# GpSimd's gathers and scatters beside the expert blocks, each pair or each one behind TensorE's turn of a block

## The chip, the core and the metric

One core of a Trainium2 chip. The metric is the time of one execution on the device in microseconds (us), median of the runs. The engines go by the profile's names: PE is TensorE, DVE VectorE, ACT ScalarE, POOL GpSimd, SP SyncE. Each has its own stream of instructions, and they meet at semaphores and, at a stage's end, at a barrier.

## What is computed

Two transformer layers over 4 sequences of 1024 tokens of width 128, float32. Each layer is an attention and a feed-forward part with 8 experts, of which every token uses 2. Cut to the part that the change touches:

```python
x = x + ga * attention(h)                       # layer 0: windowed, layer 1: full
h = layernorm(x) * (1 + cb) + sb
gate = softmax(h @ Wg.T + bg)                   # 8 experts
tp, ti = top_k(gate, 2)
hid = gelu(einsum('td,efd->tef', h, W1) + b1)   # F = 512 in layer 0, 256 in layer 1
out = einsum('tef,edf->ted', hid, W2) + b2
x = x + gb * sum of the two chosen experts' out, weighted by tp
```

In layer 1 the feed-forward part is preceded by a causal attention of its own. The norms, gates and residuals around them are left out here.

## The kernel before

Only the rows of the chosen experts are computed. A router gives each of a token's two choices a slot in a table `moe_rows` in device memory, sorted by expert and padded to blocks of 256 rows. POOL **scatters** normalised tokens to their slots by indirect DMAs of 128 rows each (`scatter`, `scatter_one`), the blocks are computed, and POOL **gathers** each token's two result rows back, again 128 rows (64 KB) an indirect DMA. Tokens are treated in halves of 2048 (batches 0 and 1, then 2 and 3), so a half is 32 scatters, 23 blocks and 32 gathers.

`block_stage` runs the 23 blocks of one half, and is called four times: moe0b and moe0c for the halves of layer 0, moe1b and moe1c for those of layer 1. In step j PE does `turn(j+1)` (L1619, transposes the next block's 256 tokens, and counts `turned` up by one), `hidden(j)` (L1630) and `out_rows(j-1)` (L1640); DVE copies the turned tokens (L1687, `xT`) and the results (L1697 or L1699, `y`); ACT issues the store of block j-3 (L1660) and does the GELUs of block j (L1672); SP issues the loads of tokens (L1602) and weights (L1606), six blocks ahead, and at the end waits for the stores. DVE adds the attention's residual in blocks 17 to 20 (L1709, L1711).

Beside the blocks the stage runs a second job, given as the object `beside`, whose methods add work to each engine's step j:

- moe0b, `RouteBeside`: routes batch 3; POOL does two deviations of norms, then the 32 scatters of the second half (L1546).
- moe0c, `GatherBeside` "moe0h": 32 gathers of the first half (L1243). They form four chunks of eight. ACT multiplies a chunk's first rows by their weights (L1279) behind the GELUs of the block that PRODUCTS names, DVE sums, gates and adds it (L1254, L1259, L1261) in the block that SUMS names. The sums feed the norm n1a: statistics on DVE, a deviation on POOL (L147), and the normalised rows, odd tiles on DVE (L166) and even ones on ACT, in blocks of their own. Last, `clear_operands` runs POOL's memsets of the next attention's operands, two sets of five (`set_up`, L2014).
- moe1b, `ScatterBeside`: 32 scatters of the second half (L1535).
- moe1c, `GatherBeside` "moe1h": 32 gathers without a norm; `store_first` then stores the four chunks.

Each engine runs its stream in program order, so an instruction that waits holds all behind it on that engine. POOL's stream in a block stage begins with one wait, `pool.wait_ge(x_in[3], 16)`, for the fourth block's tokens; afterwards its transfers go one after the other. The stage ends when all engines have reached a barrier, each through a drain (L1588), and SP has seen the last store.

Of the kernel before, what the change touches and what calls it, by code (L numbers as in the profile page):

```python
# [1094 lines left out]
class RouteBeside:  # L1095
# [92 lines left out]
    def gpsimd(self, pool):  # L1188

        M, N1, N2, b = self.M, self.N1, self.N2, self.B_  # L1190
        N1.deviation(pool, b)
        N2.deviation(pool, b)
        for k in (b - 1, b):
            for n in range(2 * TPB):
                M.scatter_one(pool, N2, k, n)
        M.wait_scattered(pool, B)


class ScatterBeside:
# [17 lines left out]
    def gpsimd(self, pool):  # L1217
        for b in range(HB, B):
            self.M.scatter(pool, self.N, b, 0, TPB)
        self.M.wait_scattered(pool, B)  # L1220


class GatherBeside:
# [3 lines left out]
    PRODUCTS = {3: 0, 5: 1, 9: 2, 11: 3}  # L1227
    SUMS = {4: 0, 6: 1, 10: 2, 12: 3}

    def __init__(self, nc, K, name, M, layer, N=None, last=None):  # L1230
        self.nc, self.K, self.name, self.M, self.layer, self.N, self.last = nc, K, name, M, layer, N, last
# [7 lines left out]
    def gather(self, first, last):  # L1239

        for n in range(first, last):
            t, c = divmod(n, 2)
            self.nc.gpsimd.indirect_dma_start(  # L1243
                self.yg[:, t, c, :], None, self.K.moe_rows,
                bass.IndirectOffsetOnAxis(ap=self.M.slot[:, c, t:t + 1], axis=0)).then_inc(self.got[t // CPT], 16)

    def vector(self, dve, j):
# [14 lines left out]
        if self.N is not None:  # L1262
            if j in (7, 13):
                b = (7, 13).index(j)
                dve.wait_ge(self.added, 2 * b + 2)
                self.N.statistics(dve, b)
            if j in (9, 15):
                self.N.normalised_odd(dve, (9, 15).index(j))
# [4 lines left out]
    def scalar(self, act, j):  # L1273
# [7 lines left out]
        if self.N is not None and j in (10, 16):  # L1281
            self.N.normalised_even(act, (10, 16).index(j))

    def gpsimd(self, pool):

        self.gather(0, 3 * TPB)
        if self.N is not None:
            self.N.deviation(pool, 0)
        self.gather(3 * TPB, 4 * TPB)
# [275 lines left out]
def block_stage(nc, K, name, M, gelu, layer, part, beside):  # L1565
# [7 lines left out]
    with ExitStack() as st:  # L1573
# [14 lines left out]
        with nc.Block() as block:  # L1588
            @block.gpsimd
            def _(pool):  # L1590
                pool.wait_ge(x_in[3], 16)
                beside.gpsimd(pool)
# [379 lines left out]
def full_attention_stage(nc, K, A, wo, M):  # L1972
# [7 lines left out]
    with ExitStack() as st:  # L1980
# [38 lines left out]
        def clear_operands(pool, beside):  # L2019
            set_up(pool, 0)  # L2020
            beside.N.deviation(pool, 1)
            set_up(pool, 1)

        with ExitStack() as s1:
            N = Norm(nc, K, "n1a", K.x, K.nat, s1)
            beside = GatherBeside(nc, K, "moe0h", M, 0, N, clear_operands)
# [547 lines left out]
def build(nc, A, out):  # L2574
    with ExitStack() as ctx:
# [30 lines left out]
        with ExitStack() as st:  # L2606
# [14 lines left out]
            block_stage(nc, K, "moe1c", M, ACT.Gelu_apprx_tanh, 1, 1, GatherBeside(nc, K, "moe1h", M, 1, None, store_first))  # L2621
# [69 lines left out]
```

## Time and profile before

| | us |
|---|---|
| median of 3 runs | 2008.08 |
| lowest, highest | 2006.59, 2008.4 |
| profiled execution | 2014.06 |
| its span, first to last instruction | 2012.2 |
| busy in the span: PE, DVE, ACT, POOL | 1631.7, 1356.8, 1157.1, 548.9 |
| mean granted clock of PE | 0.893 |

Stages in the trace of that execution, by their block turns: moe0b from 627 to 731, moe0c from 737 to 844, moe1b from 1827 to 1881, moe1c from 1886 to 1962. The shares over the span are means of stages with different limits, so the rows below are read by stage. In a timeline row the first number is the start in us from the span's start, the second the duration, and the bracket tells how long the engine sat idle before it and what ended that.

### The profile page before, as it was taken

The page shows a single profiled execution, that of the slowest core. Times are in us where ns is not written, and L with a number is a line of the kernel's source. Part 1 is how long each engine was busy: PE and PEld are TensorE (multiplying, and loading weights), DVE is VectorE, ACT ScalarE, POOL GpSimd, SP SyncE. Part 2 cuts the span into 40 slices and gives each one's busy share as a digit, 9 for nine tenths or more (in the row PEclk, how much of TensorE's full clock was granted, in tenths as well). Part 3 has the DMA queues.
Part 4 walks back from the last instruction along what each step waited for, and adds up shares of the span by engine and source line. Part 5 has one row for each costly group of instructions (what it writes and reads, how often), then busy time and mean ns, then how long its engine had stood idle before and what let it go on. Part 6 is the DMA issues. An engine that isn't in the chain of part 4 may idle for free. (4 is left out here: it accounts for less than half of the span.)

```text
span 2012.2 us, 34676 instructions
## 1 busy us (share of the span) xinstructions
PE 1631.7 (81%) x11792; PEld 964.6 (48%) x11792; DVE 1356.8 (67%) x3356; ACT 1157.1 (58%) x3025; POOL 548.9 (27%) x624
## 2 busy tenths in 40 slices
PE   7799999999997979747999999999999734436670
PEld 3377877877776868621222222222222234425660
DVE  4655566657654425388999999999999187762452
ACT  3366676766664435352888888888888633112230
POOL 2133332322642347351001001001000020155436
PEclk8799999999998989875999999999999966657895
DMA  5122211111114657251010100000000000016662
GB/s 175 26 64 67 62 47 31 31 31 32 48 46 156 214 190 238 94 159 44 18 27 18 27 18 26 18 26 18 27 18 3 1 0 4 3 33 214 193 188 63
DMA packets 89450, 135.91 MB, mean 68 GB/s; under 512 B 18836, under 2 KB 59540, under 8 KB 89276
## 3 DMA queue, kind: packets, MB, share of 16 engines
q1 hardware_dynamic: 65676, 97.77, 16.6%
q0 software_dynamic: 10352, 23.87, 3.9%
q10 hardware_dynamic: 13248, 12.06, 1.8%
q8 instruction: 95, 1.56, 0.3%
q14 instruction: 79, 0.65, 0.1%
HBM read 82.24 MB, written 35.28 MB: 58 GB/s over the span
## 5 line engine op out<-in xcount | busy, mean ns | idle before, releaser
L2270 DVE TENSOR_REDUCE q_max<-s_ps 128x1 f32<-128x1024 f32 x512 | 598.3, 1219 | 13.8 <-PE s_ps L2161 6.3
L2251 ACT ACTIVATE probs<-s_ps 128x512 f32<-128x512 f32 x1024 | 535.5, 602 | 124.3 <-PE s_ps L2182 124.2
L2161 PE MATMUL s_ps<-k_stack,q_stack 64*128 64x512 bf16 x1024 | 351.3, 396 | 16.9 <-PEq L98 8.6
L2182 PE MATMUL s_ps<-q_stack,k_stack 64*128 64x512 bf16 x1024 | 319.4, 384 | 20.3 <-ACT probs L2251 15.9
L2196 PE MATMUL o_ps<-probs,v_aug 128*32 128x512 f32 x2048 | 273.6, 606 | 0.7 <-ACT probs L2251 0.7
L2182 PEld LDWEIGHTS s_ps<-q_stack,k_stack 64*128 64x128 bf16 x1024 | 78.4, 94 | 334.3 <-ACT probs L2251 282.5
L1060 POOL TENSOR_TENSOR probs<-probs,p_rsum 128x512 f32<-128x512 f32 x128 | 132.9, 1039 | 332.8 <-DVE p_rsum L1037 332.3
L938 ACT ACTIVATE probs<-s_biased,s_min 128x128 f32<-128x128 f32 (+1 forms) x512 | 197.7, 391 | 40.1 <-DVE s_min L1031 38.7
L803 PE MATMUL score_ps<-k_pad,q_bd 128*128 128x128 f32 x1024 | 146.3, 286 | 0.0
L1031 DVE CUSTOM_DVE_ANT_0 s_biased<-score_ps,nbias 128x128 f32<-128x128 f32 (+1 forms) x512 | 115.8, 282 | 40.5 <-PE score_ps L803 39.2
L1786 POOL CAST neg_max_parts<-neg_max 16x128 bf16<-16x128 f32 x32 | 9.1, 283 | 474.4 <-DVE neg_max L2278 474.4
L2161 PEld LDWEIGHTS s_ps<-k_stack,q_stack 64*128 64x128 bf16 x1024 | 77.3, 94 | 113.1 <-DVE q_max L2270 104.1
L803 PEld LDWEIGHTS score_ps<-k_pad,q_bd 128*128 128x128 f32 x1024 | 125.7, 193 | 7.4 <-issue 1.0
L961 DVE TENSOR_SCALAR q_bd<-proj_ps,qscale 64x512 f32<-64x512 f32 x64 | 48.4, 757 | 108.3 <-PE proj_ps L783 105.2
L1043 DVE COPY probsT<-probsT_ps 128x512 f32<-128x512 f32 x128 | 86.6, 677 | 35.1 <-PE probsT_ps L814 34.5
L938 ACT ACTIVATION_READ_ACCUMULATOR probs<-s_biased,s_min 128x1 f32 x512 | 98.1, 192 | 0.0
L888 ACT ACTIVATE q_bd<-proj_ps,qscale 64x512 f32<-64x512 f32 x64 | 43.7, 683 | 83.9 <-PE proj_ps L783 83.9
L814 PE MATMUL probsT_ps<-ident,probs 128*128 128x128 f32 x512 | 78.0, 275 | 3.9 <-POOL probs L1060 3.9
L829 PE MATMUL o_ps<-probsT,v_shift 128*64 128x64 f32 x1024 | 73.5, 235 | 9.1 <-ACT oT L946 8.9
L814 PEld LDWEIGHTS probsT_ps<-ident,probs 128*128 128x128 f32 x512 | 62.1, 142 | 36.8 <-issue 31.6
L1546 POOL DMA_INDIRECT moe_rows<-hk,moe_slot x64 | 66.0, 1031 | 48.4 <-DVE moe_slot L1521 33.4
L1535 POOL DMA_INDIRECT moe_rows<-n1d_hat,moe_slot x64 | 63.1, 985 | 56.6 <-DVE moe_slot L1521 23.8
(352 smaller groups left out, 2913.2 us busy)
## 6 DMA issues: line engine op xcount, KB each, us to landing
moe0b_wblock<-in_L_ffn_blocks SPq DMA_DIRECT2D x23, 578.0 KB, 4.2
moe0c_wblock<-in_L_ffn_blocks SPq DMA_DIRECT2D x23, 578.0 KB, 4.4
v_shift<-v_tiles SPq DMA_DIRECT2D x32, 256.0 KB, 3.1
v_shift<-v_tiles SPq DMA_DIRECT2D x32, 224.0 KB, 3.6
qk_parts_dram<-qk_parts SPq DMA_DIRECT2D x16, 384.0 KB, 2.6
q_stack<-qk_parts_dram SPq DMA_DIRECT2D x192, 32.0 KB
k_stack<-qk_parts_dram SPq DMA_DIRECT2D x192, 32.0 KB
moe_rows<-zero_rows POOLq DMA_DIRECT2D x23, 256.0 KB, 2.3
```

The source lines that it names most:

```text
L803: m = nc.tensor.matmul(sp_[g % 2][:, i, :], qbd[:, h % 2, j, :], kk[:, h % 2, BLK * j:BLK * j + P], start=True, stop=True)
L814: m = nc.tensor.transpose(tp[:, i, :], pr[:, k % 3, i, :], K.ident[:])
L829: m = nc.tensor.matmul(op[a * BLK:(a + 1) * BLK, i, :], src[:, a * HD0:(a + 1) * HD0], pt[:, k % 2, i, a * BLK:(a + 1) * BLK], start=True, ...
L938: r = nc.scalar.activation(pr[:, g % 3, i, own], sb_[:, g % 2, i, own], ACT.Exp, scale=-1.0, bias=mn[:, g % 4, i:i + 1], accum_out=sm[:, g ...
L1031: q = v.tensor_tensor_reduce(sb_[:, g % 2, i, own], sp_[g % 2][:, i, own], nbias[:, h % PAIRS, own], 1.0, 3e38, ALU.add, ALU.min, mn[:, g ...
L1043: v.tensor_copy(pt[:, k % 2], tp[:]).then_inc(pt_out, 1)
L1060: nc.gpsimd.tensor_tensor(pb, pb, bc(ri[:, g % 4, :], 2, P), ALU.mult).then_inc(normed, 1)
L2161: mm = nc.tensor.matmul(s1[u % 2][:, c * CH:(c + 1) * CH], qs[head_rows(m), quad % 4, j, qt * P:(qt + 1) * P], ks[head_rows(m), quad % 4, ...
L2182: nc.tensor.matmul(bank_of("exp", 4 * k + pos)[:], ks[head_rows(m), quad % 4, j, kt * P:(kt + 1) * P], qs[head_rows(m), quad % 4, j, half ...
L2196: m = nc.tensor.matmul(op[32 * h:32 * h + 32, :], va[:, quad % 2, kt, h, :], pr[:, k % 2, h, :], start=(kt == 0), stop=(kt == TPB - 1))
L2251: nc.scalar.activation(pr[:, k % 2, HEADS[pos], :], bank_of("exp", n)[:], ACT.Exp).then_inc(sm["exp"], 1)
L2270: v.tensor_reduce(mx[:, h % 4, col:col + 1], s1[u % 2][:], AX.X, ALU.max).then_inc(sm["maxed"], 1)
```

## The change

POOL's one wait at the head of a block stage goes. In its place `block_begun(j)` waits until PE has turned j blocks (`turned` at least j, at most 23, the number of blocks), and each job calls it between its transfers:

- `RouteBeside`: ahead of each pair of scatters, with j from 12 to 19 for batch 2, and from 20 on for batch 3, so that the last five pairs all have j = 23;
- `ScatterBeside`: ahead of each scatter n, with j = n + 1, so that scatters 22 to 31 all have j = 23;
- `GatherBeside`: ahead of each pair of gathers p, with j = p + 1 (`per_block` is 2 in both uses).

The combining steps are worked out from the pairs: products behind blocks 6, 10, 14, 18 in place of 3, 5, 9, 11, sums in blocks 7, 11, 15, 19 in place of 4, 6, 10, 12. The norm's statistics go from blocks 7 and 13 to 12 and 20, its normalised rows from 9 and 15 (odd) and 10 and 16 (even) to 15 and 22, and 16 and 22. In `clear_operands` the second deviation goes ahead of the first set of memsets.

```diff
--- before.py
+++ after.py
@@ -1185,13 +1185,15 @@
             a.copy(M.tot[:, b % 2, :, 1:],
                    self.counts[:, TPB * E:2 * TPB * E].rearrange("p (t e) -> p e t", e=E)).then_inc(M.counted, 1)
 
-    def gpsimd(self, pool):
+    def gpsimd(self, pool, block_begun):
 
         M, N1, N2, b = self.M, self.N1, self.N2, self.B_
         N1.deviation(pool, b)
         N2.deviation(pool, b)
         for k in (b - 1, b):
             for n in range(2 * TPB):
+                if n % 2 == 0:
+                    block_begun(12 + (k - b + 1) * TPB + n // 2)
                 M.scatter_one(pool, N2, k, n)
         M.wait_scattered(pool, B)
 
@@ -1214,9 +1216,10 @@
     def scalar(self, act, j):
         pass
 
-    def gpsimd(self, pool):
-        for b in range(HB, B):
-            self.M.scatter(pool, self.N, b, 0, TPB)
+    def gpsimd(self, pool, block_begun):
+        for n in range(4 * TPB):
+            block_begun(n + 1)
+            self.M.scatter_one(pool, self.N, HB + n // (2 * TPB), n % (2 * TPB))
         self.M.wait_scattered(pool, B)
 
 
@@ -1224,10 +1227,11 @@
 
 
 
-    PRODUCTS = {3: 0, 5: 1, 9: 2, 11: 3}
-    SUMS = {4: 0, 6: 1, 10: 2, 12: 3}
-
-    def __init__(self, nc, K, name, M, layer, N=None, last=None):
+    def __init__(self, nc, K, name, M, layer, per_block, N=None, last=None):
+        self.per_block = per_block
+        steps = [(c + 1) * 2 * CPT // per_block + 2 for c in range(2 * HB)]
+        self.PRODUCTS = {min(j, NBK - 1): c for c, j in enumerate(steps)}
+        self.SUMS = {min(j + 1, NBK): c for c, j in enumerate(steps)}
         self.nc, self.K, self.name, self.M, self.layer, self.N, self.last = nc, K, name, M, layer, N, last
 
     def buffers(self, st):
@@ -1236,10 +1240,12 @@
         (self.first, self.summed, self.gated, self.added, *self.got) = K.sems(
             st, name, "first", "summed", "gated", "added", *(f"gathered{c}" for c in range(2 * HB)))
 
-    def gather(self, first, last):
+    def gather(self, first, last, block_begun):
 
         for n in range(first, last):
             t, c = divmod(n, 2)
+            if n % self.per_block == 0:
+                block_begun(1 + n // self.per_block)
             self.nc.gpsimd.indirect_dma_start(
                 self.yg[:, t, c, :], None, self.K.moe_rows,
                 bass.IndirectOffsetOnAxis(ap=self.M.slot[:, c, t:t + 1], axis=0)).then_inc(self.got[t // CPT], 16)
@@ -1260,12 +1266,12 @@
             dve.wait_ge(self.gated, c + 1)
             v.tensor_tensor(K.x[:, ts, :], K.x[:, ts, :], yg[:, ts, 0, :], ALU.add).then_inc(self.added, 1)
         if self.N is not None:
-            if j in (7, 13):
-                b = (7, 13).index(j)
+            if j in (12, 20):
+                b = (12, 20).index(j)
                 dve.wait_ge(self.added, 2 * b + 2)
                 self.N.statistics(dve, b)
-            if j in (9, 15):
-                self.N.normalised_odd(dve, (9, 15).index(j))
+            if j in (15, 22):
+                self.N.normalised_odd(dve, (15, 22).index(j))
 
     def tensor(self, pe, j):
         pass
@@ -1278,15 +1284,15 @@
             for t in range(c * CPT, (c + 1) * CPT):
                 self.nc.scalar.activation(self.yg[:, t, 0, :], self.yg[:, t, 0, :], ACT.Copy,
                                           scale=self.M.weight[:, 0, t:t + 1]).then_inc(self.first, 1)
-        if self.N is not None and j in (10, 16):
-            self.N.normalised_even(act, (10, 16).index(j))
-
-    def gpsimd(self, pool):
-
-        self.gather(0, 3 * TPB)
+        if self.N is not None and j in (16, 22):
+            self.N.normalised_even(act, (16, 22).index(j))
+
+    def gpsimd(self, pool, block_begun):
+
+        self.gather(0, 3 * TPB, block_begun)
         if self.N is not None:
             self.N.deviation(pool, 0)
-        self.gather(3 * TPB, 4 * TPB)
+        self.gather(3 * TPB, 4 * TPB, block_begun)
         self.last(pool, self)
 
 
@@ -1588,8 +1594,7 @@
         with nc.Block() as block:
             @block.gpsimd
             def _(pool):
-                pool.wait_ge(x_in[3], 16)
-                beside.gpsimd(pool)
+                beside.gpsimd(pool, lambda j: pool.wait_ge(turned, min(j, NBK)))
 
             @block.sync
             def _(sp):
@@ -2017,13 +2022,13 @@
         sm = dict(zip(ATT_SEMS, K.sems(st, "att1", *ATT_SEMS)))
 
         def clear_operands(pool, beside):
+            beside.N.deviation(pool, 1)
             set_up(pool, 0)
-            beside.N.deviation(pool, 1)
             set_up(pool, 1)
 
         with ExitStack() as s1:
             N = Norm(nc, K, "n1a", K.x, K.nat, s1)
-            beside = GatherBeside(nc, K, "moe0h", M, 0, N, clear_operands)
+            beside = GatherBeside(nc, K, "moe0h", M, 0, 2, N, clear_operands)
             block_stage(nc, K, "moe0c", M, ACT.Gelu, 0, 1, beside)
             gather_qkv_stage(nc, K, A, M, N, v_nat, parts,
                              lambda sp, quad: load(sp, sm[f"loaded{quad}"], quad, 0, quad))
@@ -2618,7 +2623,7 @@
                     store_chunk(pool, K, out, c, stored)
                 pool.wait_ge(stored, 16 * NCH // 2)
 
-            block_stage(nc, K, "moe1c", M, ACT.Gelu_apprx_tanh, 1, 1, GatherBeside(nc, K, "moe1h", M, 1, None, store_first))
+            block_stage(nc, K, "moe1c", M, ACT.Gelu_apprx_tanh, 1, 1, GatherBeside(nc, K, "moe1h", M, 1, 2, None, store_first))
             gather_stage(nc, K, "moe1g", M, 1, out)
 
 
```

POOL's stream near the end of moe0c, before (`moe0h_yg` holds the gathered rows; `n1a_rstd` is a deviation, the fills are the two `set_up`s):

```order
L1243 DMA moe0h_yg<-moe_rows,moe_slot 128x128 x8
L2014 MEMSET q_stack 128x2048
L2014 MEMSET k_stack 32x4096 x2
L2014 MEMSET v_aug 128x1024
L2014 MEMSET v_aug 128x32
L147 TENSOR_TENSOR n1a_rstd<-n1a_ve,neghalf 128x8
L2014 MEMSET q_stack 128x2048
L2014 MEMSET k_stack 32x4096 x2
L2014 MEMSET v_aug 128x1024
L2014 MEMSET v_aug 128x32
```

and now:

```order
L1249 DMA moe0h_yg<-moe_rows,moe_slot 128x128 x8
L147 TENSOR_TENSOR n1a_rstd<-n1a_ve,neghalf 128x8
L2019 MEMSET q_stack 128x2048
L2019 MEMSET k_stack 32x4096 x2
L2019 MEMSET v_aug 128x1024
L2019 MEMSET v_aug 128x32
L2019 MEMSET q_stack 128x2048
L2019 MEMSET k_stack 32x4096 x2
L2019 MEMSET v_aug 128x1024
L2019 MEMSET v_aug 128x32
```

The second deviation, which waits for DVE's statistics, now stands ahead of both sets of memsets instead of between them.

ACT's stream early in moe1c, before (`moe1c_hid` are GELUs, two a block; `moe1h_yg` the products of a chunk; `moe_rows<-moe1c_y` the store of a block):

```order
L1672 ACTIVATE moe1c_hid<-moe1c_hps 128x256 x6
L1660 DMA moe_rows<-moe1c_y 128x256
L1672 ACTIVATE moe1c_hid<-moe1c_hps 128x256 x2
L1279 ACTIVATE moe1h_yg<-moe1h_yg,moe_weight 128x128 x4
L1660 DMA moe_rows<-moe1c_y 128x256
L1672 ACTIVATE moe1c_hid<-moe1c_hps 128x256 x2
L1660 DMA moe_rows<-moe1c_y 128x256
L1672 ACTIVATE moe1c_hid<-moe1c_hps 128x256 x2
L1279 ACTIVATE moe1h_yg<-moe1h_yg,moe_weight 128x128 x4
```

and now:

```order
L1677 ACTIVATE moe1c_hid<-moe1c_hps 128x256 x6
L1665 DMA moe_rows<-moe1c_y 128x256
L1677 ACTIVATE moe1c_hid<-moe1c_hps 128x256 x2
L1665 DMA moe_rows<-moe1c_y 128x256
L1677 ACTIVATE moe1c_hid<-moe1c_hps 128x256 x2
L1665 DMA moe_rows<-moe1c_y 128x256
L1677 ACTIVATE moe1c_hid<-moe1c_hps 128x256 x2
L1665 DMA moe_rows<-moe1c_y 128x256
L1677 ACTIVATE moe1c_hid<-moe1c_hps 128x256 x2
L1285 ACTIVATE moe1h_yg<-moe1h_yg,moe_weight 128x128 x4
L1665 DMA moe_rows<-moe1c_y 128x256
```

The products of the first chunk stand behind the GELUs of block 6 instead of block 3; the second chunk's, behind block 5 above, now come behind block 10, past the rows shown. The scatters of moe0b and moe1b stand in the same order as before; what changes there are the waits ahead of them.

## Rows read from the trace of the kernel before

**Rows 1.** Waits of moe0c (730 to 845): us in total, times, longest

```profile
ACT moe0h_yg L1279 <- DMA moe0h_yg<-moe_rows,moe_slot: 13.8, 3, 7.2
```

**Rows 2.** Timelines, moe1c: start, us, engine, line, what [idle before <-releaser]

```profile
1891.64 0.98 POOL L1243 DMA_INDIRECT moe1h_yg<-moe_rows,moe_slot  x1 [17.82 <-DVE moe1c_xT L1687]
...
1903.78 0.40 ACT L1279 ACTIVATE moe1h_yg<-moe1h_yg,moe_weight 128x128 f32<-128x128 f32 x1 [7.31 <-DMA moe1h_yg<-moe_rows,moe_slot]
```

**Rows 3.** Timeline of PE, moe0c: turns 1, 9, 10, 18, 19 and 23

```profile
737.39 0.69 PE L1619 MATMUL moe0c_xps<-ident,moe0c_xin 128*128 128x128 f32 x2 [9.31 <-DMA moe0c_xin<-moe_rows]
...
766.99 0.38 PE L1619 MATMUL moe0c_xps<-ident,moe0c_xin 128*128 128x128 f32 x2
...
776.43 0.38 PE L1619 MATMUL moe0c_xps<-ident,moe0c_xin 128*128 128x128 f32 x2
...
806.38 0.38 PE L1619 MATMUL moe0c_xps<-ident,moe0c_xin 128*128 128x128 f32 x2
...
813.33 0.66 PE L1619 MATMUL moe0c_xps<-ident,moe0c_xin 128*128 128x128 f32 x2 [3.05 <-DVE moe0c_xT L1687]
...
829.66 0.38 PE L1619 MATMUL moe0c_xps<-ident,moe0c_xin 128*128 128x128 f32 x2
```

**Rows 4.** Timeline of DVE, moe0c, and a residual's product in moe1c

```profile
806.58 0.42 DVE L1697 TENSOR_TENSOR moe0c_y<-moe0c_yps,moe0c_wblock 128x256 f32<-128x256 f32 x1 [2.86 <-PE moe0c_yps L1640]
...
807.00 5.74 DVE L166 TENSOR_SCALAR nat<-x,n1a_mv,n1a_rstd 128x128 f32<-128x128 f32 x4
...
1946.94 0.68 DVE L1709 TENSOR_TENSOR moe1c_gx<-nat,mod_rows 128x512 f32<-128x512 f32 x1
```

**Rows 5.** Timeline of POOL, moe0c: the norm's two deviations and the last memsets

```profile
779.44 1.68 POOL L147 TENSOR_TENSOR n1a_rstd<-n1a_ve,neghalf 128x8 f32<-128x8 f32 x1 [4.27 <-DVE n1a_ve L142]
...
802.00 1.67 POOL L147 TENSOR_TENSOR n1a_rstd<-n1a_ve,neghalf 128x8 f32<-128x8 f32 x1 [0.24 <-DVE n1a_ve L142]
...
812.64 1.20 POOL L2014 MEMSET v_aug<- 128x1024 f32 x2
```

**Rows 6.** POOL's barrier events: moe0b, moe0c, a scatter-only stage, moe1b

```profile
L1588 POOLq EVENT_SEMAPHORE  x2: 17/17/17, 730.7 to 730.7; - x2
...
L1588 POOLq EVENT_SEMAPHORE  x2: 17/17/17, 844.0 to 844.1; - x2
...
L291 POOLq EVENT_SEMAPHORE  x2: 17/17/17, 1823.0 to 1823.1; - x2
...
L1588 POOLq EVENT_SEMAPHORE  x2: 17/17/17, 1881.4 to 1881.5; - x2
```

**Rows 7.** Timeline of POOL, last scatter of the stage ahead of moe1b

```profile
1817.91 0.96 POOL L1535 DMA_INDIRECT moe_rows<-n1d_hat,moe_slot  x1 [0.30 <-issue]
```

**Rows 8.** Timeline of PE: the last turns of moe0b and moe1b

```profile
718.04 0.38 PE L1619 MATMUL moe0b_xps<-ident,moe0b_xin 128*128 128x128 f32 x2
...
1873.05 0.41 PE L1619 MATMUL moe1b_xps<-ident,moe1b_xin 128*128 128x128 f32 x2 [0.28 <-DVE moe1b_xT L1687]
```

**Rows 9.** Windows: busy us (x) PE PEld DVE ACT POOL, PEclk, DMA share, GB/s

```profile
813.00:818.40 5.40, 5.07 (x26) 4.56 (x27) 1.05 (x3) 1.86 (x4) 0.78 (x2) 0.71 0.47 158
1840.00:1873.00 33.00, 32.36 (x228) 30.25 (x227) 17.89 (x39) 12.00 (x32) 25.09 (x26) 1.00 0.92 300
```

**Rows 10.** Timeline of PE, moe1c: turns 1, 4, 12, 13, 14 and 23

```profile
1886.41 0.69 PE L1619 MATMUL moe1c_xps<-ident,moe1c_xin 128*128 128x128 f32 x2 [7.56 <-DMA moe1c_xin<-moe_rows]
...
1892.82 0.38 PE L1619 MATMUL moe1c_xps<-ident,moe1c_xin 128*128 128x128 f32 x2
...
1921.74 0.38 PE L1619 MATMUL moe1c_xps<-ident,moe1c_xin 128*128 128x128 f32 x2
...
1923.72 0.38 PE L1619 MATMUL moe1c_xps<-ident,moe1c_xin 128*128 128x128 f32 x2
...
1927.72 0.41 PE L1619 MATMUL moe1c_xps<-ident,moe1c_xin 128*128 128x128 f32 x2 [0.69 <-DVE moe1c_xT L1687]
...
1953.51 0.41 PE L1619 MATMUL moe1c_xps<-ident,moe1c_xin 128*128 128x128 f32 x2 [0.27 <-DVE moe1c_xT L1687]
```

## The prediction

> **What bounds the kernel now.** The change touches the four stages that run the expert blocks, moe0b, moe0c, moe1b and moe1c, so I read those first: which engine each waits for, and what ends each. The waits of moe0c show ScalarE waiting 13.8 us, 3 times, for gathered rows [rows 1]. In moe1c the first such wait is 7.31 us: the first gather starts at 1891.64, 5.23 us after the first turn (1886.41) because POOL's one wait is for the fourth block's tokens, and ScalarE asks for the chunk after block 3 [rows 2, 10]. ScalarE does its GELUs in order, so a late product stops TensorE's next matmul. Then I read TensorE's turns, one per block. In moe0c a block takes 3.73 us when nothing is late (29.95 us for the eight turns from 776.43 to 806.38), but one interval is 9.44 us (766.99 to 776.43), and the five from 806.38 take 23.28 us instead of 18.65 [rows 3]. The second stall is VectorE's: four normalisations at line 166 take 5.74 us while POOL clears the operands of the next attention, and TensorE waits 3.05 us for the token copy behind them [rows 3, 4].
>
> Last, what ends a stage. Every engine waits for a barrier there, and POOL comes to it through a drain. In the stage with no blocks, where only scatters are left at the end, the last scatter starts at 1817.91 and POOL reaches the barrier at 1823.0: 5.1 us [rows 6, 7]. The last store of a block and POOL's arrival compete for the end of a stage, so a scatter issued late enough goes onto the path.
>
> **The change, part by part.** Times in a stage are counted from its first turn or as a shift of its end.
>
> *Scatters of moe0b.* POOL waits for a turn ahead of each pair. With the pairs numbered from 12 and the wait capped at 23 turns, the last five pairs, ten scatters, may all start only after the last turn. That turn starts at 718.04 and takes about 0.4 [rows 8]. One scatter costs 0.96 us and 0.30 between two [rows 7], so the tenth starts 9 x 1.26 = 11.4 us after the first, at 729.9, and POOL is at the barrier 5.1 us later, at 735.0 instead of 730.7 [rows 6]: 4.3, and 0.2 for the waits themselves: **+4.5**. Bounds: if the 0.30 between two vanished it would be +1.7; with a scatter stretched now and then by VectorE, +5.
>
> *Scatters of moe1b.* One scatter per block here, number n after n+1 turns; n = 22 to 31, ten again, are left after the last turn at 1873.05 [rows 8]. 1873.05 + 0.45 + 11.4 + 5.1 = 1890.0 against 1881.4 [rows 6]: 8.6, and 0.3 for ten waits: **+8.9** (+6 to +9.6 by the same bounds). The price is larger than in moe0b since a block takes 1.98 us here, so TensorE is done sooner after its last turn.
>
> Is there a gain that pays for it? Of the 33.00 us from 1840 to 1873, with scatters running freely and the DMA engines 0.92 busy, TensorE is busy 32.36 at clock 1.00 [rows 9]. So the scatters cost the block loads nothing that TensorE feels. The Trainium skill ("DMA: Bandwidth & Descriptors", section "Queues, rings and completion order") says that a DMA engine goes round its queues packet by packet, by which every indirect transfer held back would quicken a block's load. By the row the quickening is worth at most the 0.64 us that TensorE was idle there, so the sum stays. The same rule speaks against the change at a stage's opening.
>
> *The opening.* The first gathers and scatters now start after the first turn rather than after the fourth block's tokens. A gather moves 64 KB, 0.2 us at the 300 GB/s of that window [rows 9]; two of them ahead of the next load in each stage, partly under waits that are there anyway: **+0.4** over the four stages, 0 to +1 each at most.
>
> *moe0c, TensorE.* The gathers start at once after the first turn and go by pairs, at 3.73 us per pair, and the products wait for blocks 6, 10, 14, 18, two blocks behind their last pair, so both waits of ScalarE should go. The first turn to the last took 829.66 - 737.39 = 92.27 [rows 3]. Off it: 9.44 - 3.73 = 5.71, and 23.28 - 18.65 = 4.63. New: VectorE has 2.86 us left in a block [rows 4]. An add over 128x512 takes 0.68 [rows 4]; the sums of a chunk are two of these and four products of a quarter of the size, which together I put at 1.2 (between one add and two): 2.6. A residual is two adds, 1.4. Block 15 has sums and a normalisation, which without memsets beside it I put at 1.3, as the residual; block 19 has sums and a residual. Each is some 1.2 over. Last turn at 92.27 - 10.34 + 2.4 = 84.3. TensorE gains 7.9.
>
> *moe0c, POOL.* But TensorE no longer ends the stage. The second deviation of the norm now waits for the statistics after block 20, and both sets of memsets stand behind it. Before, the first set ran ahead of it, under the blocks. From the turn at 776.43 with the statistics behind it to the first deviation at 779.44 is 3.0 us [rows 3, 5]; block 20 has a residual in front, 1.4, so the deviation starts 4.4 after the last turn, at 88.7. Deviation and one set took 802.00 to 813.84 (812.64 + 1.20), 11.84, of which 10.2 the set [rows 5]. So 88.7 + 11.84 + 10.2 = 110.7, and the drain, of which the 5.1 us behind a scatter's start are the bound: without the scatter's own 0.96 it is at most 4.1, without its landing I take 2.9. The end is at 113.6. The stage ended 844.0 - 737.4 = 106.6 after its first turn [rows 3, 6]: **+7.0**, although TensorE is 7.9 earlier. With the norm's last normalisation beside memsets at block 22 VectorE ends late too, by some 4.6 as in the old stall, but TensorE's last turn was 14.3 us ahead of the stage's end (829.66 to 844.0), so that side ends at 84.3 + 14.3 + 4.6 = 103.2, still ahead of POOL. Bounds +4.6 (statistics ready two us earlier, no overrun of VectorE) and +8.5.
>
> *moe1c.* Pairs are no hold here: two gathers need 2.52 us, a block 1.98. The gathers run back to back from just after the first turn, some 4.4 us earlier than before, and a chunk of eight lands 3.3 us after its last issue (1891.64 + 7 x 1.26 = 1900.46 against the product at 1903.78 [rows 2]): ready at 12.9, 23, 33 and 43 us, while the products are reached at about 16, 26, 36 and 46. No wait of ScalarE is left. The cost of a chunk without such a wait is nearly what the third chunk pays now: its turn takes 1927.72 - 1923.72 = 4.00 instead of 1.98, +2.0, of which 0.69 is a wait for the token copy behind VectorE's sums [rows 10]. First to fourth turn: 6.41; nineteen turns of 1.98: 37.6; three chunks: 6.0; the fourth meets a residual in the same block: 2.0 + 1.0; the other residuals: 0.7. Sum 53.7 against 1953.51 - 1886.41 = 67.10: -13.4. The fourth pause, near 3 us, should lower TensorE's clock for a while: after the 3.05 us of moe0c the granted clock was 0.71 from 813 to 818.4, part of that stretch at the lower of the two levels, and of the 4.63 us lost there 1.6 were lost after the wait [rows 3, 9]: +1.5. So **-11.9**; bounds -14.5 (no drop, VectorE less late) and -7.4 (a drop at each pause).
>
> **Sum:** 4.5 + 8.9 + 0.4 + 7.0 - 11.9 = +8.9. The profiled execution took 2014.06 (span 2012.2), so it would take 2023.0; it stands 5.98 above the median of the runs, 2008.08, and I put the same shift on the median: **2017.0 us**.
>
> **Rivals.** *The clock drops at every chunk's pause in moe1c.* For it: a pause did it in moe0c, and each chunk here makes TensorE pause for 2.0 us in all. Against: behind the third chunk's pause the turn took 0.41 us, near the 0.38 of an undisturbed one, and not 0.66 as at the lower clock [rows 3, 10]. Three further drops of 1.5 are +4.5, in all +13.4: **2021.5**. The Trainium skill ("TensorE: Matmul & The Clock Gate", Part 1) calls the slow clock the default, which activity lifts; by that rule a pause is charged twice, and this rival is what it would do here.
>
> *The change does not do what it says.* In moe1c the pair wait never binds, and the gathers there open into the block loads; if they land so late that the products wait as much as before, only the gain of moe1c goes: +20.8, **2029**.
>
> *The ends are cheap.* Scatters a little faster at the end, statistics early, moe1c at its best: 3.5 + 4.6 + 8 - 14.5 = +1.6, **2009.7**, no change that can be measured.
>
> *Faster: POOL's tails are covered.* If the other engines did not need POOL at a stage's end until its next work, moe0b and moe1b would cost nothing and moe0c would keep its 7.9: -7.9 - 11.9 + 0.4 = -19.4, **1989**. The three tails together (4.5, 8.9 and, in moe0c, 7.0 + 7.9 = 14.9) come to 28.3, and it decides at 15.4: below that the gain is over 4 us. Against it: in the stage that ends with scatters alone nothing of the 5.1 us was spared [rows 6, 7].
>
> **How the numbers follow.** A measurement of this kernel can tell about 0.2%, 4 us: below 2004.1 is faster, above 2012.1 slower. Forecast 0.60 (slower), clock rival 0.15 (slower), waits stay 0.05 (slower), cheap ends 0.15 (same), covered tails 0.05 (faster). So slower 0.80, same 0.15, faster 0.05. The range runs from the cheap ends to a little past the clock rival, which leaves out the covered tails, the waits and parts of the ends: 2009.5 to 2023.
>
> **What would show it.** In the profile after: ten scatters behind the last turn of moe0b and moe1b, and the barrier 5.1 us after the last; in moe0c no wait of ScalarE for gathers, a last turn about 84 us after the first, and POOL's memsets ending some 26 us after it; in moe1c a first turn to last of about 55 us. If the stage ends stay where they were, or if the turns of moe1b come faster than 1.98, the tails or the load argument are wrong; if ScalarE still waits for gathers, the steps are.

## The result and the profile after

The changed kernel took 2022.83 us (median of 8 runs, 2020.33 to 2025.71), the kernel before in the same comparison 2008.8 (8 runs, 2006.59 to 2013.46): ratio 1.0068, interval 1.0057 to 1.0079, so about 14 us slower. The forecast was 2017.0, slower, with a range of 2009.5 to 2023.0. The profiled execution of the changed kernel took 2023.23, with a span of 2021.4 against 2012.2: 9.2 us more, where the sum said 8.9. Of these 9.2 the four stages below make 7.7; 1.7 lie ahead of moe0b's first turn (629.41 against 627.72), where the change touches nothing.

The time is read by stage. First, what ends each of the four block stages, from the barrier's rows of the profile after (line 1594 now; SP's COMPARE_BRANCH comes when the last store has landed, POOL's when its own work is done, POOL's EVENT_SEMAPHORE releases all):

```profile
L1594 POOLq EVENT_SEMAPHORE  x2: 17/17/17, 737.3 to 737.3; - x2
...
L1594 SPq COMPARE_BRANCH  x1: 41/41/41, 732.1 to 732.1; - x1
...
L1594 POOLq COMPARE_BRANCH  x1: 38/38/38, 734.4 to 734.4; - x1
...
L1594 POOLq EVENT_SEMAPHORE  x2: 17/17/17, 856.6 to 856.7; - x2
...
L1594 SPq COMPARE_BRANCH  x1: 33/33/33, 844.6 to 844.6; - x1
...
L1594 POOLq EVENT_SEMAPHORE  x2: 17/17/17, 1902.5 to 1902.6; - x2
...
L1594 SPq COMPARE_BRANCH  x1: 33/33/33, 1894.4 to 1894.4; - x1
...
L1594 POOLq EVENT_SEMAPHORE  x2: 17/17/17, 1970.9 to 1971.0; - x2
...
L1594 SPq COMPARE_BRANCH  x1: 33/33/33, 1970.7 to 1970.7; - x1
```

In moe0b, moe0c and moe1b SP is ready first, by 5, 12 and 8 us, and everything waits for POOL. Before, these barriers were released at 730.7, 844.0 and 1881.4 [rows 6], and SP's rows stood 0.2 to 0.3 us ahead of that, so the stores ended all three:

```profile
L1588 SPq COMPARE_BRANCH  x1: 41/41/41, 730.4 to 730.4; - x1
...
L1588 SPq COMPARE_BRANCH  x1: 33/33/33, 843.8 to 843.8; - x1
...
L1588 SPq COMPARE_BRANCH  x1: 33/33/33, 1881.2 to 1881.2; - x1
```

Only moe1c, the last of them, still ends with its stores. What POOL is doing meanwhile stands in its timeline (start, duration, what, idle before):

```profile
720.33 1.40 POOL L1552 DMA_INDIRECT moe_rows<-hk,moe_slot  x1 [1.07 <-PE moe0b_xps L1624]
...
732.13 0.96 POOL L1552 DMA_INDIRECT moe_rows<-hk,moe_slot  x1 [0.30 <-issue]
...
831.67 1.66 POOL L147 TENSOR_TENSOR n1a_rstd<-n1a_ve,neghalf 128x8 f32<-128x8 f32 x1 [21.06 <-DVE n1a_ve L142]
833.30 1.79 POOL L2019 MEMSET q_stack<- 128x2048 f32 x1
...
852.55 1.17 POOL L2019 MEMSET v_aug<- 128x1024 f32 x2
...
1886.05 0.96 POOL L1552 DMA_INDIRECT moe_rows<-n1d_hat,moe_slot  x1 [1.19 <-PE moe1b_xps L1624]
...
1897.43 0.96 POOL L1552 DMA_INDIRECT moe_rows<-n1d_hat,moe_slot  x1 [0.31 <-issue]
```

The first pair of rows are the first and the last of the ten scatters behind moe0b's last turn (11.8 us from one to the other), the next three the second deviation of moe0c, the first memset behind it and the last, and the last pair the first and last of the ten scatters of moe1b. These answer to [rows 5, 7]. TensorE's side, for [rows 3, 8, 10]:

```profile
719.67 0.38 PE L1624 MATMUL moe0b_xps<-ident,moe0b_xin 128*128 128x128 f32 x2
...
744.00 0.69 PE L1624 MATMUL moe0c_xps<-ident,moe0c_xin 128*128 128x128 f32 x2 [14.29 <-DMA moe0c_xin<-moe_rows]
...
811.50 0.41 PE L1624 MATMUL moe0c_xps<-ident,moe0c_xin 128*128 128x128 f32 x2 [0.94 <-DVE moe0c_xT L1692]
...
827.77 0.41 PE L1624 MATMUL moe0c_xps<-ident,moe0c_xin 128*128 128x128 f32 x2 [1.16 <-DVE moe0c_xT L1692]
...
1885.36 0.41 PE L1624 MATMUL moe1b_xps<-ident,moe1b_xin 128*128 128x128 f32 x2 [0.28 <-DVE moe1b_xT L1692]
...
1907.63 0.69 PE L1624 MATMUL moe1c_xps<-ident,moe1c_xin 128*128 128x128 f32 x2 [16.47 <-DMA moe1c_xin<-moe_rows]
...
1926.40 0.38 PE L1624 MATMUL moe1c_xps<-ident,moe1c_xin 128*128 128x128 f32 x2
...
1930.12 0.41 PE L1624 MATMUL moe1c_xps<-ident,moe1c_xin 128*128 128x128 f32 x2 [1.59 <-DVE moe1c_xT L1692]
...
1961.09 0.41 PE L1624 MATMUL moe1c_xps<-ident,moe1c_xin 128*128 128x128 f32 x2 [2.78 <-DVE moe1c_xT L1692]
1961.34 1.82 PE L1635 MATMUL moe1c_hps<-moe1c_xT,moe1c_wblock 128*128 128x256 f32 x4
```

In moe0c the last turn is at 827.77 - 744.00 = 83.8 us after the first, against 92.3; in moe1c at 1961.09 - 1907.63 = 53.5, against 67.1. A chunk's block in moe1c takes 1930.12 - 1926.40 = 3.72 us and the wait is VectorE's alone. The waits of moe1c list none for gathered rows any more:

```profile
POOL moe1h_yg L1249 <- PE moe1c_xps L1624: 10.5, 2, 10.2
...
PE moe1c_xps L1624 <- DVE moe1c_xT L1692: 8.0, 5, 2.8
```

The second row's 8.0 us are waits for token copies: three of 1.59 behind the first three chunks, one of 0.41 behind a residual, and 2.78 behind the last chunk, whose block has a residual too. The granted clock of the stretches behind a chunk's pause (the third number from the end, here 1.00 and 0.79, is the clock; behind it stand the DMA share and GB/s):

```profile
1926.00:1932.00 6.00, 4.41 (x33) 4.05 (x32) 4.18 (x10) 1.60 (x5) 4.65 (x5) 1.00 0.97 313
1957.00:1965.00 8.00, 5.22 (x26) 4.63 (x26) 6.02 (x14) 1.52 (x4) 0.75 (x1) 0.79 0.21 67
```

Behind the pause of 1.59 us it stays at the upper of its two levels; behind the last pause of 2.78, where the residual meets the sums, part of the stretch is at the lower one, and four matmuls take 1.82 us instead of 1.03.

From first turn to POOL's barrier event, the stages of every kernel that follows are (us, by the same two rows; two profiles each of the kernel before, the changed one and best):

| | moe0b | moe0c | moe1b | moe1c | span |
|---|---|---|---|---|---|
| before | 103.0, 102.8 | 106.6, 106.3 | 54.1, 54.6 | 75.4, 75.9 | 2012.2, 2012.8 |
| changed | 107.9, 107.9 | 112.6, 112.0 | 63.0, 63.4 | 63.3, 63.8 | 2021.4, 2020.7 |
| scatters_free | 103.0 | 112.8 | 54.5 | 63.2 | 2006.9 |
| memsets_old | 108.3 | 109.8 | 62.8 | 63.2 | 2018.6 |
| memsets_first | 107.7 | 104.2 | 63.5 | 64.4 | 2012.4 |
| gathers_free | 108.0 | 114.1 | 63.4 | 66.6 | 2027.0 |
| scatter_pairs | 108.2 | 113.7 | 53.9 | 62.7 | 2011.3 |
| best, twice | 103.2, 103.4 | 98.9, 98.8 | 54.8, 54.5 | 63.0, 62.9 | 1992.9, 1993.5 |
| best_moe1c_before | 103.2 | 98.6 | 54.5 | 76.1 | 2005.0 |
| best_moe0c_before | 102.8 | 106.2 | 55.0 | 62.8 | 2001.5 |

Where two kernels have a stage alike, moe0b and moe1b agree within 0.9 us, moe0c and moe1c within 1.7 (moe0c of the changed kernel, 112.0 to 113.7; moe1c, 62.7 to 64.4), which is how small a term this can tell.

### The profile page after: what moved, and what is told of

Same layout as the page of the kernel before. It is cut to its first block and busy times, and to the rows that moved or that the text cites. A ratio compares the mean times of both kernels' runs of the same rounds, so it can differ in the third digit from the quotient of the medians.

```text
span 2021.4 us, 34677 instructions
## 1 busy us (share of the span) xinstructions
PE 1624.2 (80%) x11792; PEld 959.4 (47%) x11792; DVE 1355.7 (67%) x3356; ACT 1158.7 (57%) x3025; POOL 548.4 (27%) x624
## 3 DMA queue, kind: packets, MB, share of 16 engines
q1 hardware_dynamic: 65676, 97.77, 16.6%
## 5 line engine op out<-in xcount | busy, mean ns | idle before, releaser
L2166 PEld LDWEIGHTS s_ps<-k_stack,q_stack 64*128 64x128 bf16 x1024 | 77.2, 94 | 113.2 <-DVE q_max L2275 104.2
L888 ACT ACTIVATE q_bd<-proj_ps,qscale 64x512 f32<-64x512 f32 x64 | 43.7, 683 | 84.4 <-PE proj_ps L783 84.3
L1552 POOL DMA_INDIRECT moe_rows<-hk,moe_slot x64 | 66.7, 1042 | 53.9 <-DVE moe_slot L1527 33.9
L1677 ACT ACTIVATE moe0c_hid<-moe0c_hps,moe0c_wblock 128x256 f32<-128x256 f32 x92 | 39.5, 473 | 62.4 <-PE moe0c_hps L1635 62.4
```

Of the source, the lines that this page charges most:

```text
L2166: mm = nc.tensor.matmul(s1[u % 2][:, c * CH:(c + 1) * CH], qs[head_rows(m), quad % 4, j, qt * P:(qt + 1) * P], ks[head_rows(m), quad % 4, ...
```

## The experiments

**The scatters' tails.** scatters_free takes the waits in moe0b and moe1b out:

```diff
-                if n % 2 == 0:
-                    block_begun(12 + (k - b + 1) * TPB + n // 2)
...
-            block_begun(n + 1)
...
+                if not isinstance(beside, GatherBeside):
+                    pool.wait_ge(x_in[3], 16)
```

> The changed kernel with the waits ahead of the scatters of moe0b and moe1b taken out and POOL's one wait for the fourth block's tokens put back in these two stages; all else as changed. Theory of the tails: moe0b from first turn to barrier 103.0 instead of 107.9, moe1b 54.1 instead of 63.0, so 13.8 us less, about 2009. Rival, indirect transfers slow the block loads: the turns of moe1b come later than 1.98 us apart in places, moe0b and moe1b gain 2 us or more less than that, and the time is over 2011.

Measured 2008.65 (10 runs), ratio to before 0.9984 (0.9972 to 0.9997). Both stages are back at 103.0 and 54.5, 13.4 us less than in the changed kernel, and the turns of moe1b's blocks 4 to 19 are 1.97 or 1.98 apart either way. The scatters beside the blocks cost TensorE nothing there. The loss comes with the hold.

Is it the hold itself, or only what it leaves for the end? scatter_pairs keeps the hold in moe1b and puts it ahead of pairs:

```diff
-            block_begun(n + 1)
+            block_begun(n // 2 + 1)
```

> The changed kernel with the wait of moe1b ahead of pairs instead of single scatters (pair p behind p+1 turns), so that the hold stays but nothing is left for the end: two scatters take 2.5 us, a block 1.98, so the 32 go nearly back to back and end before the last turn. Theory that only what is issued behind the last turn costs: moe1b 54.1 to 54.6 instead of 63.0, the other stages unchanged, span 8.5 to 9 us less. Rival, each wait on POOL costs time of its own or the hold itself slows the stage: moe1b stays over 57.

Measured 2013.15, one run; moe1b 53.9. Its end:

```profile
L1594 POOLq EVENT_SEMAPHORE  x2: 17/17/17, 1893.3 to 1893.4; - x2
...
L1594 POOLq DRAIN  x1: 2662/2662/2662, 1883.3 to 1883.3; - x1
...
L1594 SPq COMPARE_BRANCH  x1: 33/33/33, 1893.1 to 1893.1; - x1
```

POOL has drained 7 us before its event, and the stores end the stage (SP's COMPARE_BRANCH at 1893.1, 0.2 us ahead). So the waits as such cost nothing; ten scatters behind the last turn cost 9 us.

**POOL's order in moe0c.** memsets_old puts the second deviation back between the two sets:

```diff
-            beside.N.deviation(pool, 1)
             set_up(pool, 0)
+            beside.N.deviation(pool, 1)
             set_up(pool, 1)
```

> The changed kernel with the second deviation put back between the two sets of memsets. Theory that POOL's tail ends moe0c: the set of 10.2 us goes back under the blocks, POOL would be at the barrier at 102.4 us, against 98 to 103 for the stores' side with line 166 stretched at block 22, so the stage is 102 to 104 instead of 112.6 and the time is 8 to 10 us less, 2013 to 2015. The first set then runs beside the normalisation of block 15, whose line 166 goes from about 1.1 to over 5 us and stops TensorE for about 3, which the gain covers. Rival, the barrier waits for something else in moe0c: the stage stays within 2 us of 112.6.

Measured 2020.09 (10 runs), ratio 1.0039 (1.0026 to 1.0051). This missed: moe0c gained 2.8 us, not 8 to 10, as the stall of block 15, put at about 3 us, is more than twice that. POOL's tail is shorter by the set, 10.2 us, but the last turn moved from 83.8 to 91.1 us after the first. The timelines of DVE, POOL and PE show where:

```profile
809.23 6.40 DVE L166 TENSOR_SCALAR nat<-x,n1a_mv,n1a_rstd 128x128 f32<-128x128 f32 x4
815.55 0.53 DVE L1692 TENSOR_SCALAR moe0c_xT<-moe0c_xps,moe_affine 128x256 f32<-128x256 f32 x1
```

```profile
808.65 1.41 POOL L1249 DMA_INDIRECT moe0h_yg<-moe_rows,moe_slot  x1 [0.30 <-issue]
810.05 1.83 POOL L2019 MEMSET q_stack<- 128x2048 f32 x1
811.94 7.14 POOL L2019 MEMSET k_stack<- 32x4096 bf16 x2
```

```profile
816.22 0.66 PE L1624 MATMUL moe0c_xps<-ident,moe0c_xin 128*128 128x128 f32 x2 [6.21 <-DVE moe0c_xT L1692]
816.67 3.62 PE L1635 MATMUL moe0c_hps<-moe0c_xT,moe0c_wblock 128*128 128x256 f32 x8
```

Line 166's four normalisations of block 15 start at 809.23 and take 6.40 us. The last gather's issue and the first set of memsets stand beside them. In the changed kernel the last gather's issue stands beside them too, but no memset, and the same four take 1.11 us (DVE, then POOL):

```profile
809.78 1.11 DVE L166 TENSOR_SCALAR nat<-x,n1a_mv,n1a_rstd 128x128 f32<-128x128 f32 x4
```

```profile
809.21 1.41 POOL L1249 DMA_INDIRECT moe0h_yg<-moe_rows,moe_slot  x1 [0.30 <-issue]
```

In memsets_old TensorE waits 6.21 us for the token copy behind, and the eight matmuls after it take 3.62 us instead of 1.89. The set's move into the tail, as the change has it, thus cost 10.2 us and saved 7.3 elsewhere, and its net price was 2.8.

memsets_first puts both sets ahead of the deviation.

```diff
-            beside.N.deviation(pool, 1)
             set_up(pool, 0)
             set_up(pool, 1)
+            beside.N.deviation(pool, 1)
```

> The changed kernel with both sets of memsets ahead of the second deviation in moe0c. POOL's end then lies about 4.4 + 1.7 + 2.9 = 9 us behind the last turn, so the stores end the stage, 14.3 behind it. The first set runs beside the normalisation of block 15 again (as with the old order), so line 166 takes about 6.4 us and the turns lose about 7.4: last turn at 91, the stage 105 to 106 instead of 112.6. If the stage is at 98 the normalisation was not disturbed; if it stays over 110, POOL's order is not what ends it.

Measured 2014.28, one run; the stage 104.2, the last turn 90.8 after the first, and the end 13.4 behind it. The stores end moe0c, a little below the 105 to 106 expected, and the stall of block 15 is there in full (one interval of 10.1 us between turns, the next of 6.2). A tail on POOL and a stall on VectorE are two prices for the same memsets, and a place is wanted that pays neither.

**The gathers.** gathers_free takes the hold out of moe0c and moe1c and keeps the later steps:

```diff
-            if n % self.per_block == 0:
-                block_begun(1 + n // self.per_block)
...
+                if isinstance(beside, GatherBeside):
+                    pool.wait_ge(x_in[3], 16)
```

> The changed kernel with the waits ahead of the pairs of gathers taken out and POOL's one wait for the fourth block's tokens put back in moe0c and moe1c; the later combining steps stay. Theory that the earlier start and the later steps, not the hold, make moe1c shorter: the first gather starts 5.2 us after the first turn instead of 1.0, each chunk is ready 4.3 us later, ACT waits 1 to 2 us for each, and moe1c's turns take 56 to 60 us instead of 53.5, the time 2025 to 2029; moe0c stays at 112.6, since POOL's last deviation sets it. Rival, the hold itself helps by leaving the loads alone: TensorE waits for tokens or weights inside the stages and both are longer by over 2 us.

Measured 2023.63 (6 runs), ratio 1.0054 (1.0035 to 1.0072). In the profile moe1c is 66.6 against 63.3, and the last turn 56.8 us after the first, at the low end of what was expected. The time expected, 2025 to 2029, was missed. Only the first chunk is waited for (POOL's first gather, ACT's first product and its next chunk's):

```profile
1914.85 0.98 POOL L1247 DMA_INDIRECT moe1h_yg<-moe_rows,moe_slot  x1 [14.13 <-DMA moe1c_xin<-moe_rows]
...
1930.50 0.40 ACT L1283 ACTIVATE moe1h_yg<-moe1h_yg,moe_weight 128x128 f32<-128x128 f32 x1 [3.74 <-DMA moe1h_yg<-moe_rows,moe_slot]
...
1939.25 1.26 ACT L1283 ACTIVATE moe1h_yg<-moe1h_yg,moe_weight 128x128 f32<-128x128 f32 x4
```

So, by this one profile, of moe1c's 12.1 us the earlier start is worth some 3.3; the later steps bring the rest. The hold as a pace brings nothing there, as two gathers take POOL 2.52 us anyway and a block 1.98; best, below, has moe1c at 63.0 without it. moe0c stood at 114.1 instead of 112.6, all of it in the opening (the fourth turn 11.81 us after the first instead of 10.38). It comes without the edit too: scatter_pairs, whose moe0c is the changed kernel's, has 113.7 and 11.52. The median is only 0.8 us above the changed kernel's 2022.83 where the span is 5.6 above, as the profiled execution, 2028.81, was the longest of its runs.

**A version without either tail.** best takes the later steps, lets scatters and gathers run, and gives POOL in moe0c the order gathers, both sets, both deviations (the lines that take the waits out stand above and are left out):

```diff
-        self.gather(0, 3 * TPB, block_begun)
-        if self.N is not None:
-            self.N.deviation(pool, 0)
-        self.gather(3 * TPB, 4 * TPB, block_begun)
+        block_begun(1)
+        self.gather(0, 4 * TPB, block_begun)
...
-            beside.N.deviation(pool, 1)
             set_up(pool, 0)
             set_up(pool, 1)
+            beside.N.deviation(pool, 0)
+            beside.N.deviation(pool, 1)
```

> Built from the readings so far: the later combining steps of the changed kernel, scatters as before, all 32 gathers back to back from the first turn on, and in moe0c POOL's order gathers, both sets of memsets, then the two deviations. If POOL's tails are the loss: moe0b 103, moe1b 54.3, moe1c 63.2; in moe0c the gathers end about 42 us after the first turn, the memsets about 62, ahead of the normalisation of block 15 at 66, so no line 166 is stretched, the last turn is at 84 and the stores end the stage at 98 instead of 106.6 before. Sum against the kernel before: -8.5 - 12.2 = -20.7 in the profile (span near 1992), with medians 18 to 23 us below the kernel before. If freely running gathers slow the block loads, the turns of moe0c or moe1c lie further apart and less than 15 us comes off.

Measured 1994.21 (4 runs) against 2010.83: ratio 0.9915 (0.9896 to 0.9934). The span is where it was expected, the gain by medians, 16.6 us, is short of the 18 to 23. A second time, beside the two runs below:

> The kernel best once more, on the chip of the two runs beside it: 1993 to 1996, the profiled execution within 1.5 us of the median, since in it no engine waits for gathers.

Measured 1996.64 (5 runs), just above the 1993 to 1996 expected, ratio 0.9926 (0.9908 to 0.9944), its profiled execution 1995.43. It beats both kernels. In moe0c POOL's timeline now reads (last gather, first and last memset, first deviation), and DVE's line 166 of block 15:

```profile
778.07 0.94 POOL L1244 DMA_INDIRECT moe0h_yg<-moe_rows,moe_slot  x1 [0.30 <-issue]
779.00 1.82 POOL L2014 MEMSET q_stack<- 128x2048 f32 x1
...
798.23 1.17 POOL L2014 MEMSET v_aug<- 128x1024 f32 x2
799.49 1.68 POOL L147 TENSOR_TENSOR n1a_rstd<-n1a_ve,neghalf 128x8 f32<-128x8 f32 x1
```

```profile
805.41 1.11 DVE L166 TENSOR_SCALAR nat<-x,n1a_mv,n1a_rstd 128x128 f32<-128x128 f32 x4
```

The memsets end at 799.4, and the four normalisations at 805.41 take 1.11 us. The first deviation has come late, 61.7 us after the first turn, but is needed only at block 15. A smaller price is left: the second set now stands beside the statistics of block 12, where VectorE's line 142, 0.17 us in the other orders, takes 1.87, and the turn behind waits 0.88 us:

```profile
792.76 1.87 DVE L142 TENSOR_SCALAR n1a_ve<-n1a_mv 128x8 f32<-128x8 f32 x1
```

**What the medians hold beyond the profiles.** By medians the loss was 14 us, by profiles 9. First, the same two kernels again:

> The kernel before once more, for a second profiled execution of it. The stage times of the two profiles differ by +9.2 us (span 2012.2 to 2021.4), the medians by 14.0. Theory A, one long execution: the first profile of before was some 5 us longer than its median, and the excess lies in the stages in which ACT waits for gathers, moe1c above all (75.4 us from first turn to barrier); this profile then has a span near 2007 and moe1c near 70 us, the other three stages within 0.5 us of 103.0, 106.6 and 54.1. Theory B, the excess lies outside the block stages (attention, opening): moe1c is 75.4 again and the stretch ahead of moe0b (627.7) or between moe0c and moe1b (983.3) is shorter by some 5. Theory C, the profile itself costs the kernel before 5 us: span 2012 again with the same stages.

> The changed kernel once more on the chip that also runs the kernel before, to settle its ratio. The four stages of the two profiles sum to +7.9 us, and of the kernel before a second profile and 21 runs stand above the first three runs. If the stages tell all, the ratio is 1.004 to 1.005 (8 to 10 us); if the medians of the first comparison hold, 1.007 (14 us). Stage times within 0.5 us of 107.9, 112.6, 63.0 and 63.3.

before_again: span 2012.8, its stages those of the first profile (table). So the first two theories fall, and the third is left. after_again: 2024.14 (4 runs), ratio 1.0067 (1.0047 to 1.0086), 13.3 us by medians, with a span of 2020.7 and the same stages. So a loss of 13 to 14 us holds up, and the profiles say 8 to 9. The runs of before scatter more than those of the changed kernel: 51 over all comparisons lie between 2006.59 and 2017.82 with a median of 2011.6, 12 of the changed one between 2020.33 and 2026.98 with 2023.3. The two profiled executions of before, 2014.06 and 2014.69, lie 5.3 and 2.5 above the medians of their own comparisons, those of the changed kernel, 2023.23 and 2022.48, 0.4 above and 1.7 below. To see which stage is shorter when it is not profiled, two kernels take best and put one stage back as it was before.

```diff
+        if layer == 1:
+            self.PRODUCTS = {3: 0, 5: 1, 9: 2, 11: 3}
+            self.SUMS = {4: 0, 6: 1, 10: 2, 12: 3}
...
-                if not isinstance(beside, GatherBeside):
+                if not isinstance(beside, GatherBeside) or layer == 1:
```

> The kernel best, with moe1c as in the kernel before (products behind blocks 3, 5, 9, 11, gathers behind the fourth block's tokens). By the profiles moe1c is then 75.4 to 75.9 instead of 63.0: +12.5 in the span. What is open is the 4 us by which the medians of after and before differ more than their profiles. Theory, waits for gathers are longer in a profiled execution than in a timed one: the profiled time here is 3 us or more above the median of the timed runs, and the medians differ from best by 8 to 9 only. Rival, the excess of before lies elsewhere: the medians differ by 12 to 13 like the profiles.

2008.03 (11 runs), ratio 0.9985 (0.9973 to 0.9998): 11.4 above best_again; the spans differ by 11.5, moe1c is 76.1. The theory of this run falls: moe1c's stalls cost as much in the timed runs as in the profiled one, whose time, 2006.85, is below the median. The other kernel does the same for layer 0, with the old steps, statistics, wait and order of POOL:

> The kernel best, with moe0c as in the kernel before (steps, order of POOL, gathers behind the fourth block's tokens). By the profiles 106.5 instead of 98.9: +7.6, of which 5.7 is the one wait for gathers at block 5 and the rest the stretched line 166 and its clock. If only waits for gathers shrink in timed runs, the medians differ by 4 to 7; if the excess lies in moe1c alone, by 7 to 8.

2000.01 (5 runs), ratio 0.9944 (0.9925 to 0.9963): 3.4 above best_again, less than either case expected, while its profiled execution, 2003.35, is 7.9 above that of best_again and moe0c is 106.2 against 98.8. That points to moe0c, but the two intervals overlap. A larger pair says the same: the kernel before and best_moe1c_before differ in moe0c alone. Their medians are 3.75 us apart (15 and 11 runs, 0.4 to 5.4 by the interval above), their spans 7.2 and 7.8 by the two profiles of before. So what the old moe0c costs more than best's is some 4 us (2 to 7) less in timed runs than in profiled ones. If that holds against the changed kernel too, the stages' 7.7 us come to about 11.5 of the 13 to 14.

A pattern goes with it. Four profiled executions lie 2.5 us or more above the median of their comparison: before twice, best_moe0c_before (3.3) and gathers_free (5.2). They are the ones in whose moe0c POOL's gathers wait for the fourth block's tokens. The other seven that have a median of several runs lie between 1.7 below and 0.6 above it. Whether that wait is the cause, and whether a profile lengthens it or these four were long draws of kernels that vary, no run shows.

## Why the prediction came out as it did

- **Scatters of moe0b**, +4.5: 107.9 - 103.0 = +4.9. The first scatter behind the last turn was stretched to 1.40 us and started 0.66 after it; the nine behind went at 1.26 as costed, and the event came 5.2 us after the tenth's start. (The 730.7 of before that the sum sets POOL against was the stores' end and not POOL's; the term is the same.)
- **Scatters of moe1b**, +8.9: 63.0 - 54.1 = +8.9. That only what is left behind the last turn costs, scatter_pairs and its one run show.
- **No gain from quieter queues.** Turns as far apart with and without the hold, 1.97 or 1.98 [rows 9]; the sentence of the Trainium skill on a DMA engine's round of its queues ("DMA: Bandwidth & Descriptors", section "Queues, rings and completion order") has no effect on TensorE here that these rows would show.
- **The opening**, +0.4: the fourth turn of moe1c came 6.92 us after the first in the changed kernel, 6.41 before; in moe0c 10.38 against 10.85. The size is within what the openings scatter, so no run shows this term.
- **moe0c, TensorE.** Last turn at 84.3 forecast, 83.8 measured. The two new stalls, priced at 1.2 each, were 0.94 and 1.16 us of waiting at the two turns behind blocks 15 and 19.
- **moe0c, POOL**, +7.0: 112.6 - 106.6 = +6.0. The deviation started 87.7 after the first turn (88.7 forecast): the last turn came 0.5 sooner, and the statistics put the deviation 3.9 behind it instead of 4.4. From there to the barrier it is 24.9 us, as summed. That line 166 of block 15 goes undisturbed was in the sum, in the 4.63 us taken off TensorE's turns; with the later steps it is worth 7.3, as memsets_old shows.
- **moe1c**, -11.9: 63.3 - 75.4 = -12.1. A chunk cost 1.74 us in place of 2.0, and the clock fell once, behind the last turn instead of ahead of it: the end comes 9.8 us after the last turn where it was 8.3.
- **The clock rival** did not come: behind pauses of 1.59 the clock stays at 1.00, behind the one of 2.78 it is at 0.79 for the stretch shown. The Trainium skill ("TensorE: Matmul & The Clock Gate", Part 1) has the slow clock as what is there without activity; the trace agrees behind the pause of 2.78 us and shows no fall behind the three of 1.59.
- **Cheap ends and covered tails** are out: the barrier waits for POOL in all three stages. **The change does not do what it says** is out too: no wait for gathered rows is left in moe1c.
- **From profile to median**, the step that failed: "I put the same shift on the median" of 2008.08. The terms sum to 8.9 and the profiles differ by 9.2, but the measured shift is 14.0. Of the 5.8 us by which the time was missed, 0.7 are the base, a median of three runs (2008.8 in the comparison), and 5.1 the shift. What the runs show in its place: a profiled execution of the kernel before is no typical run of it. It lies 5.3 and 2.5 us above the median, one of the changed kernel does not, and some 4 us of that are moe0c's, by the pair before and best_moe1c_before. Why, and the last 2 us or so, stay open.
- **Luck.** The range held the time by 0.2 us, and its upper end was there for the clock rival, which did not come. The match of 8.9 with 9.2 has luck in it too: the stages differ by 7.7.

## What to carry to other kernels

When transfers are held back to the steps of a loop, count those whose step number lies behind the loop's last: they run one after another with nothing beside them, and the stage's barrier waits for the last. What keeps its own engine free may be pressing another: before moving a block of memsets, look at which instruction of the neighbouring engine will stand beside them, and find the stretch where neither end needs it. A single profile tells the terms; how a profiled execution stands to the median has to be taken from many runs of both kernels.

## What was not expected

Line 166 on VectorE takes 1.11 us for four tiles alone, and 5.74, 6.06 and 6.40 beside POOL's memsets, which lose next to nothing by it (the two on `k_stack` 7.07 to 7.14 us in every profile). In the changed kernel, where it stands at block 22 (DVE's timeline, then POOL's):

```profile
836.35 6.06 DVE L166 TENSOR_SCALAR nat<-x,n1a_mv,n1a_rstd 128x128 f32<-128x128 f32 x4
```

```profile
835.15 7.10 POOL L2019 MEMSET k_stack<- 32x4096 bf16 x2
```

The normalisations end at 842.41, 0.16 us behind the pair of memsets (842.25); in memsets_old they end at 815.63, 0.1 behind the first memset of the pair (811.94 and half of 7.14). Single ones take up to 3.61 us, a little over a memset's 3.50. So they don't run slower all along beside a memset; by these times they stand until one ends. The Trainium skill ("SBUF — State Buffer", section "SBUF: two separate sides") calls what the two engines share an exclusive lock, held for a whole instruction, and not a split of bandwidth; these rows agree.

The kernel before varies from 2006.6 to 2017.8 between runs, 11 us, while best lies within 5 us (9 runs, 1992.75 to 1997.75). No run here shows why.
